# An eight-core FFN kernel: the first five weight blocks in a new order, the residual added on chip, the last two w2 loads issued by ScalarE

## The chip, the cores and the metric

The kernel runs on one Trainium2 chip, on all 8 cores. Each core computes one of the eight batches (512 tokens of width 2048) with the same program and its own x; no core talks to another. The metric is the device time of one execution in microseconds, that of the slowest core.

A core has five engines that run side by side and wait for each other by semaphores: TensorE (PE, matmul), VectorE (DVE), ScalarE (ACT), GpSimd (POOL), and SyncE (SP), which here only issues DMAs. Each engine takes its own instructions strictly in the order of its program. SBUF is the memory on chip; PSUM holds the results of matmuls in eight banks.

## The reference, cut to what matters

```python
def cond(x, weight, lora_A, lora_B_w, labeler_index):          # x: [8, 512, 2048]
    result = jnp.einsum('bsd,od->bso', x, weight)
    low = jnp.einsum('bsd,bdr->bsr', x, lora_A[labeler_index])  # rank 32, A chosen per batch
    return result + jnp.einsum('bsr,or->bso', low, lora_B_w) * 0.5

def ffn(y, weight):                                             # int8 by rows, both sides
    w_int8, w_scale = quantize_sym_int8(weight)                 # scale = max|row| / 127
    y_int8, y_scale = quantize_sym_int8(y)
    return (y_int8 @ w_int8.T) * y_scale * w_scale.T

out = x + ffn(cond(x, ...), ffn_weight)
```

## The kernel before, in words

The first product, y = cond(x), needs more than one half-precision pass, since its result is rounded to integers afterwards. So w and x are each split into a high and a low part, and each block of 128 output columns is the sum high·high + high·low + low·high. The 16 blocks of w (k = 0 to 15) arrive one by one (1 MB each, with 128 more columns for the LoRA matrix B). Blocks 0 to 2 (`EARLY`) are split in a 32-bit format (`w_early`, `early_high`, `early_low`), because x is still arriving in pieces; from block 3 on w and x are scaled by a power of two and split into f16 halves (`w_halves`, `x_halves`). The factor for x comes from a sum of |x| over the model width, which TensorE makes with a matrix of ones (`sum_sizes`, 16 matmuls into `sums_ps`) and VectorE turns into `factor` (`x_factors`).

For a block k from 3 on, ScalarE takes the maximum over its rows (`w_sum`; GpSimd combines the partitions, VectorE makes the factor in `w_scales`), ScalarE writes the high half (`w_high`), VectorE the low half (`w_low`), and both do the same for B (`b_high`, `b_low`). w lands in two slots (`w_raw`); a load waits until the block two before it has been split. TensorE's products of a block (`products`, 48 matmuls of 128x512 and one for LoRA, `lora_up`) go to one of four banks, which ScalarE (`take_y`) or, for blocks 0 to 2, VectorE (`take_early`) empties into y; VectorE keeps the largest |y| of each token (`y_largest`). The last three blocks are computed in two halves of the tokens, so there are 19 such units, u = 0 to 18.

The LoRA path: `lora_down` (32 matmuls with A), a copy by ScalarE (`low_parts`), a matmul that spreads the 32 ranks over four groups (`spread_low`), and `stack_low`, by which VectorE makes high and low parts of the result.

At the same time w2, the second weight, is turned to integers in 16 blocks (j = 0 to 15, 1 MB each, two slots `w2_raw`): VectorE reduces a block to maxima (`w2_largest`), GpSimd combines the partitions, VectorE makes the scales and the product (`w2_scales`), ScalarE rounds (`round_w2`). A load into a slot waits for `w2_scales` of the block two before.

When half of the tokens are done, TensorE turns the maxima (`turn_tops`), VectorE makes the scales (`half_scales`), TensorE spreads them (`spread_factors`), VectorE and ScalarE write y as integers (`quantise`, `y_to_ints`). The output phase has 16 units of 16 matmuls (128 tokens t by 512 columns q; t = 0, 1 of q = 0, 1 first, then t = 2, 3 of them, then q = 2, then q = 3), four banks in turn. Units of q = 3, the last four, need w2 blocks 12 to 15. VectorE scales each result (`finish`). For the first eight results GpSimd then adds x by a DMA that accumulates into the result (`add_x`), and SyncE stores when that has landed; for the last eight, the half of x that they need is loaded once (`x_again`, 4 x 512 KB) and VectorE adds it. The loads of w2 blocks 14 and 15 stand in SyncE's queue behind the third and the sixth store.

The order on every engine is written out by hand. In rows of the profile the buffer numbers are left out, so that w and w2, `w_raw` and `w2_raw`, `w_early`, `w_ints` (w2) and so on lose their digits; L275 is the load of a w block, L282 that of a w2 block, L306 of `x_again`, L316 a store, L352 an accumulating DMA.

## Time and profile before

| | before |
|---|---|
| median of 3 runs | 283.55 us (283.13 to 284.96) |
| profiled execution: own time, span of its slowest core (3) | 285.44 us, 283.2 us |
| spans of cores 0 to 7 | 279.8, 278.0, 280.8, 283.2, 275.9, 278.6, 278.5, 275.0 us |
| PE busy on core 3 | 257.5 us (91%) |
| DVE busy | 213.9 us (76%) |
| ACT busy | 144.9 us (51%) |
| chain that ended last, by engine | DVE 47%, PE 21%, issue 15%, DMA 9%, POOL 4% |
| HBM read, written | 43.25 MB, 4.19 MB |

The profile shows core 3, the slowest. PE being busy 91% does not say that it is the only bound: the chain that ended last runs mostly over VectorE. Times are from the start of the span.

### The profile page before, as it was taken

To read this page: it belongs to the slowest core of one execution; us is meant where nothing else is said; L and a number is where in the kernel's file an instruction comes from. 1 tells how busy PE (TensorE), PEld (TensorE's weight loads), DVE (VectorE), ACT (ScalarE), POOL (GpSimd) and SP (SyncE) were. 2 spreads that over 40 slices of the span, in tenths; PEclk is the share of its full clock that TensorE was granted. 3 is DMA by queue.
4 is the path that set the end of the run, shared out by engine and by line. 5 is a ranking of instruction groups with operands and counts; after the bars stand their busy time and mean duration, and the time that the engine had idled before them with its cause. 6 is when DMAs were issued, how large, how long until landed. Compare 5 with 4: busy or idle time off the path is not lost.

```text
span 283.2 us, 3248 instructions; the slowest of 8 cores (275.0 to 283.2 us)
## 1 busy us (share of the span) xinstructions
PE 257.5 (91%) x1277; PEld 144.7 (51%) x1277; DVE 213.9 (76%) x245; ACT 144.9 (51%) x152; POOL 36.4 (13%) x47
## 2 busy tenths in 40 slices
PE   8799999999999999999999999889999993950994
PEld 3477787854444444444444488768654441420341
DVE  1477499999699999999999999988399307318643
ACT  2899268564785786787677686228234200202000
POOL 0400000013021221201221110100006103100000
PEclk9899999999999999999999999979999997795698
DMA  7993522282647555755756644134375991970411
GB/s 127 389 326 105 216 98 61 99 305 87 239 162 283 187 219 207 265 189 176 289 185 213 216 148 148 27 124 150 71 226 57 171 245 53 100 266 0 150 74 74
DMA packets 11182, 47.65 MB, mean 168 GB/s; under 512 B 1376, under 2 KB 1376, under 8 KB 7328
## 3 DMA queue, kind: packets, MB, share of 16 engines
q1 hardware_dynamic: 9936, 45.09, 46.5%
q0 software_dynamic: 1232, 2.36, 7.1%
q8 instruction: 10, 0.16, 0.2%
q14 instruction: 4, 0.03, 0.0%
HBM read 43.25 MB, written 4.19 MB: 168 GB/s over the span
## 4 chain that ended last, share of the span: by engine, by line
DVE 47%; PE 21%; issue 15%; DMA 9%; POOL 4%; ACT 2%; SPq 1%; POOLq 0%; DVEq 0%
DVE w_halves L582 10%; DVE w_part L623 9%; PE bank L897 7%; DVE w_inverse L631 5%; DMA w_raw<-w 4%; DVE w_bytes L635 4%; DVE y_tops L618 3%; DMA result<-x 3%; DVE x_halves L563 3%; POOL w_scale L346 3%; DMA x_raw<-xt 3%; PE bank L790 3%; DVE x_raw L558 2%; PE bank L787 2%; PE bank L784 2%
## 5 line engine op out<-in xcount | busy, mean ns | idle before, releaser
L843 PE MATMUL bank<-x_halves,w_halves 128*128 128x512 f16 (+1 forms) x240 | 81.7, 340 | 0.0
L844 PE MATMUL bank<-x_halves,w_halves 128*128 128x512 f16 (+1 forms) x240 | 81.5, 340 | 0.0
L845 PE MATMUL bank<-x_halves,w_halves 128*128 128x512 f16 (+1 forms) x240 | 81.5, 339 | 0.0
L897 PE MATMUL bank<-w_ints,y_ints 128*128 128x512 bf16 x256 | 61.4, 404 | 16.0 <-DVE result L669 16.0
L430 ACT ACTIVATE w_ints<-w_bytes 128x2048 bf16<-128x2048 int8 x16 | 30.4, 1900 | 48.1 <-DVE w_bytes L635 48.1
L623 DVE TENSOR_REDUCE w_part<-w_raw 128x128 f32<-128x2048 f32 x16 | 36.4, 2278 | 23.7 <-DMA w_raw<-w 23.7
L897 PEld LDWEIGHTS bank<-w_ints,y_ints 128*128 128x128 bf16 x256 | 26.1, 103 | 50.1 <-issue 18.5
L635 DVE TENSOR_TENSOR w_bytes<-w_raw,w_inverse 128x2048 int8<-128x2048 f32 x16 | 36.7, 2292 | 0.6
L413 ACT ACTIVATE w_halves<-w_raw,w_factor 128x2048 f16<-128x2048 f32 x13 | 26.0, 2003 | 20.1 <-DVE w_factor L578 20.1
L843 PEld LDWEIGHTS bank<-x_halves,w_halves 128*128 128x128 f16 x240 | 23.7, 99 | 20.0 <-issue 2.3
L845 PEld LDWEIGHTS bank<-x_halves,w_halves 128*128 128x128 f16 x240 | 23.8, 99 | 18.4
L844 PEld LDWEIGHTS bank<-x_halves,w_halves 128*128 128x128 f16 x240 | 23.8, 99 | 17.2
L582 DVE SCALAR_TENSOR_TENSOR w_halves<-w_raw,w_factor,w_halves 128x2048 f16<-128x2048 f32 x13 | 30.5, 2346 | 2.1 <-ACT w_halves L413 2.1
L341 POOL PARTITION_ALL_REDUCE w_all<-w_top x13 | 14.4, 1110 | 101.7 <-ACT w_ints L408 59.4
L408 ACT ACTIVATE w_ints<-w_raw 128x2048 bf16<-128x2048 f32 x11 | 21.0, 1908 | 7.9 <-DMA w_raw<-w 7.7
L346 POOL PARTITION_ALL_REDUCE w_scale<-w_part x16 | 11.4, 710 | 87.3 <-DVE w_part L623 87.3
L669 DVE SCALAR_TENSOR_TENSOR result<-bank,y_scale,w_scale 128x512 f32<-128x512 f32 x16 | 11.7, 746 | 8.6 <-PE bank L897 8.6
L631 DVE RECIPROCAL w_inverse<-w_scale 128x128 f32<-128x128 f32 x16 | 15.3, 953 | 0.5
L389 ACT ACTIVATE x_halves<-x_raw 128x1024 f16<-128x1024 f32 x8 | 8.4, 1053 | 13.5 <-DVE x_raw L558 13.5
L424 ACT ACTIVATE abs_ps<-bank,w_unscale 128x512 f32<-128x512 f32 (+1 forms) x16 | 9.1, 567 | 9.5 <-PE bank L853 8.8
L513 DVE TENSOR_TENSOR early_low<-x_raw,early_high 128x1024 fp32r<-128x1024 f32 (+1 forms) x10 | 9.9, 1013 | 5.2 <-ACT early_high L382 5.2
L618 DVE TENSOR_TENSOR y_tops<-abs_ps,y_tops 128x512 f32<-128x512 f32 (+1 forms) x18 | 10.8, 602 | 3.8 <-ACT abs_ps L424 3.3
(91 smaller groups left out, 284.1 us busy)
## 6 DMA issues: line engine op xcount, KB each, us to landing
w_raw<-w SPq DMA_DIRECT2D x16, 1024.0 KB, 4.8
w_raw<-w SPq DMA_DIRECT2D x14, 1088.0 KB, 6.3
out<-result SPq DMA_DIRECT2D x16, 256.0 KB, 3.9
x_raw<-xt SPq DMA_DIRECT2D x6, 512.0 KB, 10.2
x_again<-x SPq DMA_DIRECT2D x4, 512.0 KB, 8.8
result<-x POOLq DMA_DIRECT2D x8, 256.0 KB, 7.6
w_raw<-w SPq DMA_DIRECT2D x6, 256.0 KB, 8.0
x_raw<-xt SPq DMA_DIRECT2D x4, 256.0 KB, 7.4
```

The lines of the kernel that those rows point to most:

```text
L346: nc.gpsimd.partition_all_reduce(w2_scale[:, j * P:(j + 1) * P], w2_part[:, j % 2, :], P, bass.bass_isa.ReduceOp.max).then_inc(w2_top_read ...
L408: copy(scratch(k), w_block(k).rearrange("p (c n) -> p c n", c=C), ACT.Abs, accum_out=w_top[:, k:k + 1]).then_inc(w_top_ready, 1)
L413: copy(half(k, 0), w_block(k), ACT.Copy, scale=w_factor[:, k:k + 1]).then_inc(w_high_ready, 1)
L430: copy(w2_ints[:, q, :, m * P:(m + 1) * P].rearrange("p (c l) n -> p c l n", l=2), w2_bytes[:, :, :, :].rearrange("p c n l -> p c l n"), A ...
L582: v.scalar_tensor_tensor(out=half(k, 1), in0=w_block(k), scalar=w_factor[:, k:k + 1], in1=half(k, 0), op0=ALU.mult, op1=ALU.subtract).then ...
L623: v.tensor_reduce(w2_part[:, j % 2, :], w2_raw[:, at, :, :, :].rearrange("p c n l -> p n c l"), AX_XY, ALU.max, apply_absolute_value=True) ...
L631: step(v.reciprocal(w2_inverse[:, j % 2, :], scale))
L635: v.tensor_tensor(w2_bytes[:, :, :, :], w2_raw[:, j % RAW_SLOTS, :, :, :], w2_inverse[:, j % 2, :].unsqueeze(1).unsqueeze(3).to_broadcast( ...
L843: mm(bank, wh[:, c, :], x_halves[:, 0, c, cols], start=c == 0, stop=False)
L844: mm(bank, wh[:, c, :], x_halves[:, 1, c, cols], start=False, stop=False)
L845: mm(bank, wl[:, c, :], x_halves[:, 0, c, cols], start=False, stop=False)
L897: last = mm(bank[:, :], y_ints[:, c, t * P:(t + 1) * P], w2_ints[:, q, c, :], start=c == 0, stop=c == C - 1)
```

## The change

At the start: 28 instead of 20 idle matmuls ahead of the first product; the sum of |x| is made in 32 columns at a time, into four groups of PSUM rows, then copied by ScalarE and summed over the groups by one more matmul; block 2 of w has its own buffer (`w_third`, `b_third`); the products of blocks 3 and 4 are interleaved (`by_x_high`, `by_x_low`); ScalarE makes the high part of the LoRA result; the orders of ScalarE and VectorE up to block 5 are new. In the middle: `take_y(15)`, `y_largest(15)` and `half_scales(0)` come earlier, `turn_tops(0)` three chunks later. At the end: all 16 results are added on VectorE from `x_again`, now 4 x 1 MB; there are no accumulating DMAs; ScalarE issues the loads of w2 blocks 14 and 15.

```diff
-    IDLE_TURNS = 20
+    IDLE_TURNS = 28
-        x_again = at("x_again", [P, NT, D // 2], F32, at_x)
+        x_again = at("x_again", [P, NT, D], F32, at_x)
...
+        def raw_slot(k):
+            return k if k < TOGETHER else (k - EARLY) % RAW_SLOTS
...
             def load_w(k):
-                sp.wait_ge(w_low_ready, w_count(k - RAW_SLOTS))
-                sp.wait_ge(b_ready, k - RAW_SLOTS + 1)
-                sp.dma_start(w_raw[:, k % RAW_SLOTS, :], w[k]).then_inc(w_loaded[k % RAW_SLOTS], DMA)
+                last = k - EARLY if k < EARLY + RAW_SLOTS else k - RAW_SLOTS
+                sp.wait_ge(w_low_ready, w_count(last))
+                sp.wait_ge(b_ready, last + 1)
+                sp.dma_start(w_raw[:, raw_slot(k), :], w[k]).then_inc(w_loaded[raw_slot(k)], DMA)
             def load_w2(j):
                 if j == 0:
-                    sp.wait_ge(low_spread, 1)
+                    sp.wait_ge(low_done, 1)
+                    sp.wait_ge(w_low_ready, w_count(EARLY - 1))
+                    sp.wait_ge(b_ready, EARLY)
...
             for n, (q, t) in enumerate(out_units):
-                if n == 3:
-                    load_w2(14)
-                elif n == 6:
-                    load_w2(15)
-                if n < ADDED:
-                    sp.wait_ge(result_added[n], DMA)
-                else:
-                    sp.wait_ge(result_ready, n - ADDED + 1)
+                sp.wait_ge(result_ready, n + 1)
...
+            def load_w2(j):                       # ScalarE
+                act.wait_ge(w2_scaled, j - RAW_SLOTS + 1)
+                act.dma_start(w2_raw[:, j % RAW_SLOTS, :, :, :], w2[j]).then_inc(w2_loaded[j % RAW_SLOTS], DMA)
...
+            act.wait_ge(x_partly_summed, 1)
+            copy(sum_parts[:, :], part_sums_ps[:, :], ACT.Copy, scale=1.0 / QUAD).then_inc(sum_parts_ready, 1)
             b_high(0)
             b_high(1)
...
             def take_early(u):
                 dve.wait_ge(y_done, u + 1)
+                dve.wait_ge(x_low_ready, u // CP + 1)
...
-                if n >= ADDED:
-                    cols = slice((q - NQ // 2) * BANK, (q - NQ // 2 + 1) * BANK)
...
+                dve.wait_ge(o_taken, n + 1)
+                dve.wait_ge(x_again_loaded[t], DMA)
+                v.tensor_tensor(result[:, n % RESULTS, :], result[:, n % RESULTS, :], x_again[:, t, cols], ALU.add
+                                ).then_inc(result_ready, 1)
...
             def sum_sizes(g):
                 for c in range(g * CG, (g + 1) * CG):
+                    rows = slice(c % QUADS * QUAD, (c % QUADS + 1) * QUAD)
...
-                    last = mm(sums_ps[:, :], ones[:, :], x_abs[:, c, :], start=c == 0, stop=c == C - 1)
+                    last = mm(part_sums_ps[rows, :], ones[:, 0:QUAD], x_abs[:, c, :], start=c < QUADS, stop=c >= C - QUADS)
+            def add_sums():
+                pe.wait_ge(sum_parts_ready, 1)
+                mm(sums_ps[:, :], ones[:, :], sum_parts[:, :], start=True, stop=True).then_inc(x_summed, 1)
...
             lora_down()
-            turn_unscales()
-            early_products(2, {4: spread_low, 12: early_up})
+            early_products(2, {1: turn_unscales, 4: spread_low, 13: early_up})
             lora_up(2)
-            arriving_products(3)
+            by_x_high(3, 0)
+            by_x_high(3, 1)
+            by_x_high(4, 0)
+            by_x_low(3)
             lora_up(3)
-            for u in range(4, UNITS):
-                products(u, {half_done[0]: {7: lambda: turn_tops(0)}, half_done[0] + 1: {2: lambda: spread_factors(0)}}.get(u))
+            by_x_low(4)
+            by_x_high(4, 1)
+            lora_up(4)
+            for u in range(5, UNITS):
+                products(u, {half_done[0]: {10: lambda: turn_tops(0)}, half_done[0] + 1: {2: lambda: spread_factors(0)}}.get(u))
```

VectorE, from the split of block 2 to that of block 3, before (x_raw is a scaling of x, x_halves a low part of x, w_early the split of block 2, the three small steps are `w_scales(3)`, low_stack is `stack_low`, w_halves is `w_low(3)`):

```order
L524 TENSOR_TENSOR w_early<-w_raw,w_early 128x2048
L573 TENSOR_SCALAR w_power<-w_all 128x1
L576 TENSOR_SCALAR w_unscale<-w_power 128x1
L578 RECIPROCAL w_factor<-w_unscale 128x1
L532 TENSOR_TENSOR b_stack<-w_raw,b_stack 64x128
L563 TENSOR_TENSOR x_halves<-x_raw,x_halves 128x1024
L558 TENSOR_TENSOR x_raw<-x_raw,factor 128x1024
L593 CAST low_stack<-spread_ps 128x512
L597 TENSOR_TENSOR low_stack<-spread_ps,low_stack 32x512 x2
L563 TENSOR_TENSOR x_halves<-x_raw,x_halves 128x1024
L558 TENSOR_TENSOR x_raw<-x_raw,factor 128x1024
L582 SCALAR_TENSOR_TENSOR w_halves_65<-w_raw,w_factor,w_halves_65 128x2048
```

The same stretch of VectorE in the change, from the first scalings of x on:

```order
L573 TENSOR_TENSOR x_raw<-x_raw,factor 128x1024 x3
L539 TENSOR_TENSOR w_early<-w_third,w_early 128x2048
L573 TENSOR_TENSOR x_raw<-x_raw,factor 128x1024
L610 TENSOR_TENSOR low_stack<-spread_ps,low_stack 32x512 x2
L573 TENSOR_TENSOR x_raw<-x_raw,factor 128x1024 x2
L588 TENSOR_SCALAR w_power<-w_all 128x1
L591 TENSOR_SCALAR w_unscale<-w_power 128x1
L593 RECIPROCAL w_factor<-w_unscale 128x1
L547 TENSOR_TENSOR b_stack<-b_third,b_stack 64x128
L573 TENSOR_TENSOR x_raw<-x_raw,factor 128x1024 x2
L597 SCALAR_TENSOR_TENSOR w_halves_63<-w_raw,w_factor,w_halves_63 128x2048
```

The low parts of x have left this stretch (all eight now stand behind the split of block 3), and `stack_low` stands directly behind the fourth scaling.

ScalarE, from the high half of block 4 on, in the change (w_ints with w_top is `w_sum`, here of blocks 5 and 6 and written to a scratch place; abs_ps from y is `take_y(0)` to `take_y(2)`):

```order
L411 ACTIVATE w_halves_64<-w_raw,w_factor 128x2048
L402 ACTIVATE b_stack<-w_raw,w_factor 128x128
L406 ACTIVATE w_ints,w_top<-w_raw 128x16x128
L411 ACTIVATE w_halves_65<-w_raw,w_factor 128x2048
L402 ACTIVATE b_stack<-w_raw,w_factor 128x128
L406 ACTIVATE w_ints,w_top<-w_raw 128x16x128
L419 ACTIVATE abs_ps<-y 128x512 x3
```

Before, the three `take_y` stood ahead of the high half of block 5; now that half and `w_sum(6)` stand ahead of them.

ScalarE at the end, in the change (w_ints from w_bytes is a rounding of w2, the first here that of block 12; the DMAs are w2 blocks 14 and 15):

```order
L438 ACTIVATE y_ints<-y 128x8x128 x4
L428 ACTIVATE w_ints<-w_bytes 128x16x128
L433 DMA w_raw<-w 128x2048
L428 ACTIVATE w_ints<-w_bytes 128x16x128
L433 DMA w_raw<-w 128x2048
L428 ACTIVATE w_ints<-w_bytes 128x16x128 x2
```

The two loads have moved from SyncE, where each stood behind stores, to a place behind one rounding each.

## Rows read from the trace of the kernel before

**Rows 1.** Waits: engine, line, waited for; us in total, times, longest.
```profile
PE bank L897 <- DVE result L669: 16.0, 2, 11.1
PE low_ps L876 <- DVE y_tops L618: 2.3, 1, 2.3
```

**Rows 2.** Chain that ended last, output phase: start us, us, what.
```profile
215.35 9.15 DMA result<-x
224.89 10.19 DMA w_raw<-w
```

**Rows 3.** VectorE's timeline: start us, us, line, operation; low halves of blocks 6, 15.
```profile
82.98 2.35 DVE L582 SCALAR_TENSOR_TENSOR w_halves<-w_raw,w_factor,w_halves 128x2048 f16<-128x2048 f32 x1
...
172.45 2.35 DVE L582 SCALAR_TENSOR_TENSOR w_halves<-w_raw,w_factor,w_halves 128x2048 f16<-128x2048 f32 x1
```

**Rows 4.** TensorE's timeline: lora_down's start and unit 14's end; core 1's lora_down.
```profile
37.36 0.39 PE L860 MATMUL low_ps<-early_high,a_stack 128*128 128x512 f32 x1
...
174.65 0.36 PE L853 MATMUL bank<-low_stack,b_stack 128*128 128x256 f32 x1
...
35.53 0.39 PE L860 MATMUL low_ps<-early_high,a_stack 128*128 128x512 f32 x1
```

**Rows 5.** Stretches: length, PE busy (count), granted clock, DMA share, GB/s; last: core 1.
```profile
0.00:9.00 9.00, 6.32 (x20) 1.00 0.77 176
9.00:14.40 5.40, 4.94 (x13) 0.74 1.04 398
186.00:188.00 2.00, 2.00 (x12) 0.50 0.27 111
...
9.00:14.40 5.40, 4.89 (x20) 1.00 1.04 360
```

**Rows 6.** Chain that ended last: eight summing matmuls.
```profile
33.04 1.76 PE abs_ps L811 x8
```

**Rows 7.** VectorE's timeline at the start.
```profile
25.48 2.36 DVE L513 TENSOR_TENSOR early_low<-x_raw,early_high 128x1024 fp32r<-128x1024 f32 x2 [0.26 <-ACT early_high L382]
...
31.46 1.23 DVE L587 TENSOR_TENSOR a_stack<-a_raw,a_stack 128x1024 fp32r<-128x1024 f32 x1
...
36.47 2.36 DVE L558 TENSOR_TENSOR x_raw<-x_raw,factor 128x1024 f32<-128x1024 f32 x2
...
65.05 2.34 DVE L582 SCALAR_TENSOR_TENSOR w_halves<-w_raw,w_factor,w_halves 128x2048 f16<-128x2048 f32 x1
```

**Rows 8.** ScalarE's timeline: LoRA copies and w_sum(6) of core 3; core 2's copies.
```profile
29.66 0.49 ACT L404 ACTIVATE b_stack<-w_raw 128x128 fp32r<-128x128 f32 x2
...
73.18 1.89 ACT L408 ACTIVATE w_ints<-w_raw 128x2048 bf16<-128x2048 f32 x1
...
33.22 0.49 ACT L404 ACTIVATE b_stack<-w_raw 128x128 fp32r<-128x128 f32 x2
```

**Rows 9.** SyncE's timeline: load of w block 6.
```profile
67.85 0.33 SPq L275 DMA_DIRECT2D w_raw<-w  x1
```

**Rows 10.** Stretches, all engines: busy (count), then granted clock, DMA share, GB/s.
```profile
216.00:225.00 9.00, 9.00 (x43) 4.09 (x42) 6.02 (x6) 1.91 (x1) 3.34 (x5) 1.00 0.98 136
230.00:234.00 4.00, 3.19 (x15) 1.27 (x13) 0.00 (x0) 0.00 (x0) 0.00 (x0) 1.00 0.91 331
242.00:244.00 2.00, 2.00 (x7) 0.75 (x6) 0.97 (x2) 1.65 (x1) 0.73 (x1) 0.57 0.99 85
```

**Rows 11.** VectorE's timeline in the output phase.
```profile
208.45 4.61 DVE L659 TENSOR_TENSOR y<-y,spread_ps 128x1024 int8<-128x1024 f32 x4
...
214.95 2.28 DVE L623 TENSOR_REDUCE w_part<-w_raw 128x128 f32<-128x2048 f32 x1
...
221.52 0.75 DVE L669 SCALAR_TENSOR_TENSOR result<-bank,y_scale,w_scale 128x512 f32<-128x512 f32 x1
...
276.36 0.69 DVE L676 TENSOR_TENSOR result<-result,x_again 128x512 f32<-128x512 f32 x1
279.81 0.69 DVE L676 TENSOR_TENSOR result<-result,x_again 128x512 f32<-128x512 f32 x1
```

More of the change, by code:

```diff
@@ L347, in w2_over_partitions @@
                                                bass.bass_isa.ReduceOp.max).then_inc(w2_top_ready, 1)
-            def add_x(n):
-                q, t = out_units[n]
-                pool.wait_ge(o_taken, n + 1)
-                nc.gpsimd.dma_start(result[:, n, :], x[t * P:(t + 1) * P, q * BANK:(q + 1) * BANK], accum_op=ALU.add
-                                    ).then_inc(result_added[n], DMA)
             for k in range(EARLY, LAG + 1):
@@ L469, in _ @@
             w_sum(5)
-            take_y(0)
-            take_y(1)
-            taken = 2
-            for k in range(LAG, NB):
+            w_high(5)
+            b_high(5)
+            w_sum(6)
+            taken = 0
+            while taken < done_with[LAG - SLOTS]:
+                take_y(taken)
+                taken += 1
+            for k in range(LAG + 1, NB):
                 while taken < done_with[k - SLOTS]:
@@ L486, in _ @@
             take_y(14)
+            take_y(15)
             round_w2(10)
-            take_y(15)
             take_y(16)
@@ L818, in turn_unscales, with by_x_high @@
                 for t in range(NT):
-                    last = mm(abs_ps[0][:, t:t + 1], unscale[:, t * P:(t + 1) * P], ident[:, 0:1], start=True, stop=True)
+                    last = mm(part_sums_ps[:, t:t + 1], unscale[:, t * P:(t + 1) * P], ident[:, 0:1], start=True, stop=True)
                 last.then_inc(unscale_turned, 1)
-            def arriving_products(k):
-                bank = banks[k][:, :]
-                wh, wl = (w_halves[k - EARLY][:, h, :, :] for h in range(2))
-                pe.wait_ge(w_low_ready, w_count(k))
+            def by_x_high(k, h):
+                if h == 0:
+                    if k >= BANKS:
+                        wait_y_taken(pe, k - BANKS)
+                    pe.wait_ge(w_high_ready, w_count(k))
+                else:
+                    pe.wait_ge(w_low_ready, w_count(k))
                 for c in range(C):
@@ L828, in arriving_products, with by_x_low @@
                         pe.wait_ge(x_high_ready, c // CP + 1)
-                    mm(bank, wh[:, c, :], x_halves[:, 0, c, :], start=c == 0, stop=False)
-                    mm(bank, wl[:, c, :], x_halves[:, 0, c, :], start=False, stop=False)
+                    mm(banks[k % BANKS][:, :], w_halves[k - EARLY][:, h, c, :], x_halves[:, 0, c, :],
+                       start=h == 0 and c == 0, stop=False)
+            def by_x_low(k):
                 for c in range(C):
```

126 lines of the change are left out of this document (62 added, 64 removed).

## The prediction, blind

> **What bounds the kernel now.** I read the waits of TensorE first, then the chain that ended last, then the timelines of VectorE and ScalarE around the places these two name. TensorE loses 16.0 us in two waits for a free bank in the output phase and 2.3 us in one wait for the maxima [rows 1]; elsewhere it runs without a gap from about 14 us on. Both long waits lead to one queue. VectorE stands at the reduction of a late w2 block (w2 blocks 14 and 15), and the chain shows why the block is late: an accumulating DMA takes 9.15 us, SyncE's store waits for it, and the load of block 14, queued behind the store, is issued only at 224.89 and lands 10.19 us later [rows 2]. Block 15 repeats this. So one bound is the order of SyncE's queue at the end.
>
> The second bound is VectorE in the middle. Its splitting of weight block k (w_low) comes every 9.94 us: from block 6 at 82.98 to block 15 at 172.45 [rows 3] it never waits for TensorE, which needs 10.6 us for a block. TensorE starts with block 15 at 174.9 [rows 4], when its split has ended at 174.8. The two arrive together; whatever delays VectorE's chain by block 6 comes back one for one at block 15.
>
> The profiled span is 283.2 us, its own time 285.44; 2.24 us lie around the span. The three plain runs have a median of 283.55, 1.9 us less than the profiled one. A measurement of this kernel tells about 1% from no change.
>
> **The start of TensorE.** Eight more idle turns bridge the gap ahead of the first product. On core 3 the granted clock was 0.74 in 9 to 14.4 us, after such a gap (1.2 GHz for part of it), on core 1 it stayed at 1.00, 2.4 GHz [rows 5], and core 1 starts the LoRA products (lora_down) at 35.53, core 3 at 37.36 [rows 4]. I take core 1's clock for all. Twenty turns took 6.3 us from 1.05 on [rows 5]; eight more at 0.22 end near 9 us, where the products begin, so they cost nothing. The 16 summing matmuls take 0.22 each, 1.76 for eight [rows 6], 3.5 in all. With 32 columns they may share the array four at a time. No row shows such a tile: between no sharing (3.5, plus 0.23 for the added sum) and full sharing (0.9 + 0.23) I take 1.4, a gain of 2.1, since the tiles write separate rows and depend on nothing of each other.
>
> The Trainium skill, TensorE: Matmul & The Clock Gate, section Measured speedup vs the span model, gives 2.38 for three column tiles; an estimate from it is 3.5 / 2.38 + 0.23 = 1.7 us, 0.3 more than my term. Against it stands the Trainium skill, TensorEngine Tiling (Array Packing), Key Properties: changing the tiling mode drains the array, and there are three changes each way; no run here shows that price.
>
> **What the start then waits for.** The last low part of x is ready at 27.8 [rows 7], so the sums end near 30.4 on core 3. ScalarE now copies the partial sums before it copies the two LoRA blocks, which moves these from 29.66 [rows 8] to 31.15. VectorE's low parts, spread and A (ending 3.03 after it: 31.46 + 1.23 [rows 7]) end at 34.2. lora_down therefore starts at 34.25: 3.1 earlier than before, not 4. The scaling of x on VectorE starts at 35.85 instead of 36.47, 0.6 earlier.
>
> Here the new order costs. In VectorE's queue stack_low stands right behind four scalings and the split of block 2, done at 42.6. It waits for 32 lora_down products (34.25 + 7.25 = 41.5), ScalarE's copy, ten products, the turning and spreading on TensorE (to 45.6), ScalarE's w_sum(3) and its new copy: 46.6. VectorE stands 4.0 us, and behind it wait four scalings of x; before, low x parts filled this time. From the first scaling to w_low(4) VectorE took 65.05 - 36.47 = 28.6 us with 0.4 of waiting [rows 7]. Now 28.0 (the copy of 0.7 went to ScalarE, one step of 0.55 came), 4.0, and 0.6 for the maximum of block 4: 35.85 + 32.6 = 68.4, 3.3 later.
>
> The split of block 4 frees the slot for block 6. Its load went out at 67.85 [rows 9], now at 71.1. ScalarE's w_sum(6) follows 5.3 us after at most (73.18 [rows 8]), and take_y(0) is now queued behind it: 76.2 + 1.9 + 0.6 = 78.7. VectorE, done with block 5 at 75.2, needs it for y_largest(0): 3.5 us more. Three maxima, one w2 reduction and its scales follow; w_low(6) starts at 87.4, 4.4 later than 82.98. TensorE reaches the fifth block at 75.6 instead of 79.2, but waits for block 6 from 86.2 to 89.75, and at block 15 again: 172.45 + 2.35 + 4.4 = 179.2 against 174.9, **4.3 us later**. The gain of the start is spent.
>
> The other moves in SyncE's queue cost nothing in this walk: w2 blocks 0 and 1 go out ahead of block 5, once VectorE has split the LoRA part of block 2 (51.2), and block 5 must wait for its slot until 56.2 in any case. Block 2 has a buffer of its own and is issued behind the last x, without a wait; it is needed at 31.7. Its 1.1 MB can hold up a neighbour core whose x is still on the way, by 3.3 us at the most (1.1 MB at the 331 GB/s of [rows 10]); I take 0, since it is queued behind x, and leave the rest to the high end.
>
> **The maxima.** take_y(15) and y_largest(15) move ahead of a rounding and a reduction, and turn_tops(0) comes three chunks later. The wait of 2.3 us goes; so does what the clock lost behind it, 0.50 in 186 to 188 and less beside it [rows 5], about 1.7. **Gain 4.0 us.** What is late next is y_largest(18), about 0.8 us in the first output unit. The y products end at 201.5, as before.
>
> **The output phase.** The accumulating DMAs leave GpSimd's queue and the stores' condition; SyncE's stores wait only for VectorE. x comes as 4 x 1 MB, issued at 201.6. Plain loads moved 331 GB/s in 230 to 234, where accumulating traffic had 136 [rows 10]: 4.2 MB in 13 us, the first MB by about 207, the last by 216. VectorE begins its results at 214.2 (before 213.0, behind quantise, 208.45 + 4.61 [rows 11]), so this is hidden; late x would cost one for one. Each result is 0.75 + 0.69, about 1.4 with overlap. A w2 block with its reduction, the wait for GpSimd and its scales, with one result step inside, is 221.52 - 214.95 = 6.6 [rows 11]. Up to the scales of block 15 VectorE has three of these and 9.6 us of results and adds: 214.2 + 29.3 = 243.5, rounded by 245.4. Block 14 is issued by ScalarE behind round_w2(12), about 217.3, needed at 227; block 15 at 227.4, needed at 237. The latter waits ask for nothing that the rounding ahead did not already have, so ScalarE stands behind neither. A load of this size landed within 5.3 in a quiet stretch (67.85 to 73.18 [rows 8, 9]), and that is hidden; the 10.2 of before would add 0.5 to 1.
>
> TensorE: 201.5, 0.8 wait, 0.8 turns and factors, 12 units of 3.45 (276.36 to 279.81 [rows 11]) = 244.5. It waits about 0.8 for block 15, then four units: 259.1. Result, add and store take 4.2 (the last add ends at 280.5 of 283.2): **263.3 us** of span on core 3.
>
> **The slowest core.** Core 2 starts those LoRA copies at 33.22, 3.56 later than core 3 [rows 8], because x arrives later. There the same walk gives lora_down at 36.85, 2.6 later, and so the end: 265.9. A stall of 2 to 4 us ahead of block 15 may bring the clock down once more, 1.7 (0 to 1.7, as after the 2.3 us wait): 267.6. With 2.24 around it 269.8; less the 1.9 of the profiled run, **268.0 us**.
>
> **Rivals.**
> *The start pays after all.* If VectorE's two waits do not appear (ScalarE early, block 6 landing sooner), 4.4 and the 1.7 of the clock go: 262. For it speaks that TensorE itself reaches the fifth block 3.6 earlier; against it, that both waits follow from the order in the queues and from durations in rows.
> *The transfers stay late.* The DMA share was 0.98 while block 14 landed in 10.2 us [rows 2, 10]. With twice the bytes of x on the way and stores between, landings of 15 us for blocks 14 and 15 would each add about 5: some 275. Against it: the accumulating transfers that filled that time are gone. The Trainium skill, DMA: Bandwidth & Descriptors, section Issuing engines are not separate DMA queues, says that transfers issued from ScalarE, SyncE and GpSimd share the same 16 engines and only issue time is saved; by that rule alone blocks 14 and 15 land as late as the engines are full. The trace agrees about the load, but the block's delay here was the wait ahead of its issue.
> *Slower than before.* x on chip is the new condition of every result. Between 242 and 244 the full engines moved 85 GB/s of accumulating traffic [rows 10]. At that rate 4.2 MB need 49 us, and the last tile (t = 3) lands near 251. The sixth result is the first to need it, at 229 in the walk above (214.2, three results 4.2, a block step 6.6 with an add 0.6, a result 1.4, a reduction 2.2); 22 us later everything ends, some 290. It decides from 15.5 us of delay on, that is below 97 GB/s. Against it: plain loads had 331.
> *The sums do not share the array*: lora_down and all behind it 1.0 later, 269.
>
> **How the numbers follow.** Forecast with the sums' variant (265 to 271): 0.56. Start pays: 0.22. Transfers late: 0.18. Slower: 0.02, and 0.02 for a cancelling of several. The low end reaches a little below the first rival, the high end up to the second: 261 to 274, which leaves out about half of each. Faster by over 1% (below 280.7): 0.96; within 1%: 0.02; slower: 0.02.
>
> **What would show it.** TensorE's waits: no bank wait above 2 us in the output phase, no wait at turn_tops(0), one of about 3.5 ahead of block 6, one of 2 to 4 ahead of block 15. VectorE: idle 4 us ahead of stack_low and 3.5 ahead of the first y_tops copy. Clock 1.00 on all cores in 9 to 14.4. Wrong would be: VectorE waiting for w2 or x behind 214 us, or w_low(6) near 83.

## The result, and the profile after

The changed kernel takes 270.63 us (median of 4 runs, 269.98 to 271.81), the kernel before 283.34 us beside it; the ratio is 0.9552, 95% interval 0.9494 to 0.9609. The prediction was 268.0 us, 261 to 274. The profiled execution took 270.53 us and its slowest core, core 7, spans 268.6 us (before 283.2, core 3). In the runs e5 to e11 below TensorE's granted clock was 0.89 to 0.97 on all cores, and in e12 0.89 on two to four of them, where the changed kernel has 0.98 to 0.99 (the kernel before took 296 to 304 us beside e5 to e11), so that no time of these eight is compared with 270.63.

Some lines of the page of the changed kernel: busy time and share of the engines; DMA issues (line's queue, count, KB each, median us to landing).

```profile
PE 254.1 (95%) x1286; PEld 141.9 (53%) x1286; DVE 218.3 (81%) x252; ACT 145.5 (54%) x154; POOL 25.5 (10%) x39
...
x_again<-x SPq DMA_DIRECT2D x4, 1024.0 KB, 11.7
...
w_raw<-w ACTq DMA_DIRECT2D x2, 1024.0 KB, 6.5
```

TensorE is busy for 254.1 us, about as long as before (257.5), in a span 14.6 us shorter. The last two w2 loads, of which that of block 14 landed 10.2 us after its issue and that of block 15 at most 7.9, now need 6.5.

TensorE's waits in the changed kernel, core 7, where [rows 1] had 16.0 and 2.3:

```profile
PE bank L862 <- DVE w_halves L597: 5.7, 2, 3.1
PE bank L789 <- ACT early_high L380: 2.0, 4, 0.8
...
PE bank L916 <- DVE result L683: 0.5, 1, 0.5
...
PE low_ps L895 <- DVE y_tops L632: 0.5, 1, 0.5
```

The 16 us of the output phase (`bank` for `result`) are 0.5, the wait for the maxima (`low_ps` for `y_tops`) is 0.5. A wait that was not there before stands at the top: 5.7 us in two waits for the low half of a weight block. In the kernel before VectorE itself stood behind the two late loads, as its longest wait on core 3 shows; in the changed kernel it has none for a DMA:

```profile
DVE w_part L623 <- DMA w_raw<-w: 23.7, 2, 12.8
```

VectorE's new waits, the same core:

```profile
DVE low_stack L610 <- ACT low_stack L465: 4.2, 1, 4.2
DVE y_tops L629 <- ACT abs_ps L419: 3.9, 1, 3.9
```

VectorE's timeline of core 7 (start us, us, line, operation, in brackets the wait ahead): `stack_low`, `y_largest(0)`, the low halves of blocks 6 and 15 (before at 82.98 and 172.45 on core 3, [rows 3]), the first result, the reduction of w2 block 15.

```profile
50.60 1.39 DVE L610 TENSOR_TENSOR low_stack<-spread_ps,low_stack 32x512 fp32r<-32x512 f32 x2 [4.15 <-ACT low_stack L465]
...
82.68 0.69 DVE L629 COPY y_tops<-abs_ps 128x512 f32<-128x512 f32 x1 [3.86 <-ACT abs_ps L419]
...
91.47 2.35 DVE L597 SCALAR_TENSOR_TENSOR w_halves<-w_raw,w_factor,w_halves 128x2048 f16<-128x2048 f32 x1
...
180.94 2.35 DVE L597 SCALAR_TENSOR_TENSOR w_halves<-w_raw,w_factor,w_halves 128x2048 f16<-128x2048 f32 x1
...
219.50 0.75 DVE L683 SCALAR_TENSOR_TENSOR result<-bank,y_scale,w_scale 128x512 f32<-128x512 f32 x1
...
241.88 2.28 DVE L637 TENSOR_REDUCE w_part<-w_raw 128x128 f32<-128x2048 f32 x1
```

The two waits of 4 us stand where the prediction put them. The split of block 6 starts at 91.47, that of block 15 at 180.94, nine periods of 9.94 later, as before. No row of the output phase has a wait for a DMA.

ScalarE's timeline, core 7: `w_sum(6)` with `take_y` right behind it, and the two w2 loads.

```profile
80.15 1.91 ACT L406 ACTIVATE w_ints<-w_raw 128x2048 bf16<-128x2048 f32 x1 [5.80 <-DMA w_raw<-w]
...
82.06 1.10 ACT L419 ACTIVATE abs_ps<-y 128x512 f32<-128x512 f32 x2
...
219.62 0.38 ACTq L433 DMA_DIRECT2D w_raw<-w  x1
...
230.81 0.34 ACTq L433 DMA_DIRECT2D w_raw<-w  x1
```

TensorE's timeline, core 7: the idle turns, the last eight summing matmuls with the groups of products around them, `lora_down`, and the first products of blocks 6 and 15.

```profile
1.05 8.49 PE L924 MATMUL spread_ps<-ones 128*128 128x512 bf16 x28 [1.05 <-DVE ones L691]
...
32.84 1.07 PE L797 MATMUL bank<-early_low,w_early 128*128 128x512 f32 x4
33.84 0.61 PE L820 MATMUL abs_ps<-x_abs,ones 128*32 128x512 bf16 x8
34.38 1.19 PE L789 MATMUL bank<-early_high,w_early 128*128 128x512 f32 x4
35.42 1.08 PE L792 MATMUL bank<-early_high,w_early 128*128 128x512 f32 x4
...
38.12 0.50 PE L879 MATMUL low_ps<-early_high,a_stack 128*128 128x512 f32 x1 [0.47 <-DVE a_stack L602]
...
93.96 0.38 PE L862 MATMUL bank<-x_halves,w_halves 128*128 128x512 f16 x1 [3.08 <-DVE w_halves L597]
...
183.44 0.37 PE L862 MATMUL bank<-x_halves,w_halves 128*128 128x256 f16 x1 [2.65 <-DVE w_halves L597]
```

From the start of the eight sums to the start of the next product 0.54 us pass (33.84 to 34.38), where [rows 6] had 1.76; what the sums cost in all is worked out further down. `lora_down` starts at 38.12 on the slowest core, no earlier than on the core that was latest before (38.04, core 2): on core 7 x itself arrives late.

### The profile page after: what moved, and what is told of

Read it like the earlier page. It is cut to its first block, busy times and chain, and to the rows that moved or that the text cites. A ratio compares the mean times of both kernels' runs of the same rounds, so it can differ in the third digit from the quotient of the medians.

```text
span 268.6 us, 3282 instructions; the slowest of 8 cores (263.5 to 268.6 us)
## 1 busy us (share of the span) xinstructions
PE 254.1 (95%) x1286; PEld 141.9 (53%) x1286; DVE 218.3 (81%) x252; ACT 145.5 (54%) x154; POOL 25.5 (10%) x39
## 4 chain that ended last, share of the span: by engine, by line
DVE 40%; PE 17%; issue 15%; DMA 14%; ACT 5%; SPq 4%; POOL 3%; POOLq 0%; DVEq 0%; ACTq 0%
DVE w_part L637 10%; DVE w_halves L597 10%; DMA x_raw<-xt 7%; PE bank L916 5%; DMA w_raw<-w 5%; DVE w_inverse L645 4%; POOL w_scale L358 3%; PE bank L862 3%; DVE y_tops L632 3%; DVE w_bytes L649 3%; PE low_ps L879 3%; PE bank L863 3%; PE bank L864 3%; DMA x_again<-x 2%; DVE result L683 2%
## 5 line engine op out<-in xcount | busy, mean ns | idle before, releaser
L862 PE MATMUL bank<-x_halves,w_halves 128*128 128x512 f16 (+1 forms) x224 | 76.3, 340 | 5.7 <-DVE w_halves L597 5.7
L864 PE MATMUL bank<-x_halves,w_halves 128*128 128x512 f16 (+1 forms) x224 | 76.1, 340 | 0.0
L863 PE MATMUL bank<-x_halves,w_halves 128*128 128x512 f16 (+1 forms) x224 | 76.0, 339 | 0.0
L916 PE MATMUL bank<-w_ints,y_ints 128*128 128x512 bf16 x256 | 55.9, 379 | 0.5 <-DVE result L683 0.5
L916 PEld LDWEIGHTS bank<-w_ints,y_ints 128*128 128x128 bf16 x256 | 24.9, 98 | 30.3 <-issue 1.0
L862 PEld LDWEIGHTS bank<-x_halves,w_halves 128*128 128x128 f16 x224 | 22.2, 99 | 24.2 <-issue 8.6
L864 PEld LDWEIGHTS bank<-x_halves,w_halves 128*128 128x128 f16 x224 | 22.3, 100 | 16.9 <-issue 0.8
L863 PEld LDWEIGHTS bank<-x_halves,w_halves 128*128 128x128 f16 x224 | 22.3, 100 | 15.9 <-issue 0.8
L353 POOL PARTITION_ALL_REDUCE w_all<-w_top x13 | 11.6, 891 | 110.8 <-ACT w_ints L406 64.7
L846 PE MATMUL bank<-x_halves,w_halves 128*128 128x512 f16 x64 | 14.2, 379 | 0.0
L380 ACT ACTIVATE early_high<-x_raw 128x1024 fp32r<-128x1024 f32 (+1 forms) x10 | 8.8, 885 | 8.8 <-DMA x_raw<-xt 8.5
```

The source lines that it names most:

```text
L862: mm(bank, wh[:, c, :], x_halves[:, 0, c, cols], start=c == 0, stop=False)
L863: mm(bank, wh[:, c, :], x_halves[:, 1, c, cols], start=False, stop=False)
L864: mm(bank, wl[:, c, :], x_halves[:, 0, c, cols], start=False, stop=False)
L916: last = mm(bank[:, :], y_ints[:, c, t * P:(t + 1) * P], w2_ints[:, q, c, :], start=c == 0, stop=c == C - 1)
```

## The experiments

Two theories are tried against each other first. The prediction's is that VectorE's two new waits eat what the new start gains. Its rival is that the start pays, and that the 12.7 us include its gain. Then the parts of the end are tried one by one.

**e1: the old start with the new middle and end.** The kernel before, with these edits alone (shortened):

```diff
-            y_largest(14); w2_largest(11); y_largest(15); half_scales(0)
+            y_largest(14); y_largest(15); half_scales(0); w2_largest(11)
-            take_y(14); round_w2(10); take_y(15); take_y(16)
+            take_y(14); take_y(15); round_w2(10); take_y(16)
-  products(u, {half_done[0]: {7: lambda: turn_tops(0)}, ...
+  products(u, {half_done[0]: {10: lambda: turn_tops(0)}, ...
   and the whole new output phase (x_again 4 x 1 MB, no add_x, load_w2(14), load_w2(15) by ScalarE)
```

> The kernel before, with its own start up to the fifth block, and with the change's order around the maxima and its output phase. Theory (the new start gives nothing at the end, because VectorE's two new waits bring the split of block 6 later): VectorE splits block 6 at 81 to 84.5 us and block 15 at 172 to 174.5 as in the kernel before, instead of 180.9 in the changed kernel, so the maxima and the output phase end earlier: about 262 to 265 us against 270.6. Rival (the new start pays, the whole gain of 12.7 us is made up of it too): 272 us or more, that is slower than the changed kernel.

Measured: 262.25 us (262.16 to 262.64), ratio 0.9244 (0.9186 to 0.9302). VectorE's timeline of its slowest core, core 6, the low halves of blocks 6 and 15:

```profile
85.06 2.35 DVE L565 SCALAR_TENSOR_TENSOR w_halves<-w_raw,w_factor,w_halves 128x2048 f16<-128x2048 f32 x1
...
174.53 2.34 DVE L565 SCALAR_TENSOR_TENSOR w_halves<-w_raw,w_factor,w_halves 128x2048 f16<-128x2048 f32 x1
```

The rival falls: the new start does not pay, it costs 8.4 us. Without it, the same end reaches 262.25. Over the cores block 6 is split at 83.1 to 85.1, a little past the 84.5 of the theory, and the time lies at the low end of its range.

**e2: the changed kernel with `take_y` ahead of `w_sum(6)`** on ScalarE.

```diff
-            w_sum(6)
             taken = 0
             while taken < done_with[LAG - SLOTS]:
                 take_y(taken)
                 taken += 1
+            w_sum(6)
```

> The changed kernel, with ScalarE's emptying of the banks of blocks 0 to 2 (take_y) put ahead of w_sum(6), so that it no longer stands behind the wait for the load of block 6. Theory: VectorE's wait of 3.9 us at the first maximum of y goes, the split of block 6 starts at about 87.5 instead of 91.5 us, and because VectorE then needs 9.94 us for each block up to block 15, the end comes 3.5 to 4 us earlier: 266.6 to 267.2 us. Rival (this wait is covered by the load of block 6, or block 6 is late for another reason): the wait moves to w_scales(6) or to the split itself, and the time stays within 1 us of 270.6.

Measured: 266.82 us (266.65 to 267.04), 3.8 less than the changed kernel. The wait at the first `y_tops` copy is gone from VectorE's list; the other remains, and TensorE's wait ahead of a block is now a single one, at block 15 (waits of VectorE and of TensorE, core 0):

```profile
DVE low_stack L610 <- ACT low_stack L465: 4.2, 1, 4.2
```

```profile
PE bank L862 <- DVE w_halves L597: 3.9, 1, 3.9
```

Over the eight cores the split of block 6 starts at 86.0 in the mean, after 89.5: 3.5 us for a wait of 3.4 to 3.9. A queue order on ScalarE, an engine that is busy 54%, was worth 3.8 us.

**e3: the changed kernel with work in the wait ahead of `stack_low`** (edit shortened). VectorE makes all scalings of x ahead of it, and the low parts of x that TensorE needs next between the steps behind it; the split of block 4 goes ahead of `w_scales(5)`.

```diff
             early_w_low(2)
-            x_scale(3)
+            for n in range(3, PIECES):
+                x_scale(n)
             stack_low()
-            x_scale(4)
-            x_scale(5)
...
+            x_low(0)
+            x_low(1)
             w_low(3)
...
-            w_scales(5)
             w_low(4)
             b_low(4)
+            w_scales(5)
```

> The changed kernel, with all scalings of x ahead of stack_low on VectorE, and low parts of x between the other steps, so that the wait ahead of stack_low has work in it. Theory: the wait of 4.2 us ahead of stack_low shrinks to below 0.5 us, the splits of blocks 3 and 4 come about 4 us earlier, so does the load of block 6, and the end: 266 to 267 us. Rival (TensorE's own early products, which get their low parts of x in another order, are the bound there): TensorE shows new waits at the products of blocks 3 and 4, and the time stays within 1 us of 270.6.

Measured: 265.58 us (264.51 to 267.88), 5.05 less than the changed kernel and a little below the range of the theory. `low_stack` has left VectorE's list of waits, and that at `y_tops` is smaller (core 4, the slowest):

```profile
DVE y_tops L629 <- ACT abs_ps L419: 2.3, 1, 2.3
```

That is why it gives more than the 4.2 us of its own wait: the split of block 4, which frees the slot for block 6, comes 5.4 us ahead of that of block 5 instead of 4.1, so the load of block 6 has a start on `y_largest(0)`, and part of the second wait goes too. Over the eight cores the split of block 6 starts 4.6 us earlier in the mean; the rest of the 5.05 us lies behind it, in the clock (below). TensorE has no wait at the products of blocks 3 and 4.

**e4: both edits.**

> The edits of the two runs before together: neither wait of VectorE. Theory (each wait delays VectorE's chain one for one, and VectorE's chain sets when block 15 can start): the split of block 6 at about 83.5 us, 7.9 earlier; TensorE then waits less than 1 us ahead of blocks 6 and 15, and the time is 262 to 264 us. Rival (after 4 us TensorE's own 10.6 us a block take over as the bound): about 266 us, no better than either edit alone.

Measured: 261.81 us (261.29 to 262.27), ratio 0.9226 (0.9165 to 0.9286), a little better than the range of the theory. It is 8.8 us below the changed kernel; the 0.4 us by which it is below e1 are less than the spread of either (261.29 to 262.27 and 262.16 to 262.64). TensorE's whole list of waits on core 1, the slowest, and VectorE's split of block 6:

```profile
PE bank L789 <- ACT early_high L380: 2.3, 4, 1.1
PE spread_ps L924 <- DVE ones L691: 1.0, 1, 1.0
PE bank L916 <- DVE result L683: 0.5, 1, 0.5
PE low_ps L895 <- DVE y_tops L632: 0.5, 1, 0.5
PE low_ps L879 <- DVE a_stack L602: 0.4, 1, 0.4
```

```profile
84.50 2.35 DVE L597 SCALAR_TENSOR_TENSOR w_halves<-w_raw,w_factor,w_halves 128x2048 f16<-128x2048 f32 x1
```

Behind the 1.0 us ahead of the idle turns no wait for VectorE above 0.5 us is left on this core (0.8 on core 2). From the first LoRA product to the end every core takes 221.2 to 221.5 us, so that the core that reaches this product last, core 1 at 38.85 us, ends last. The two waits together were the whole price of the new start. Without them block 6 is split 2.1 us earlier than in e1 in the mean of the cores, and the mean span is 1.3 us shorter; in the time, which the slowest core sets, this can't be told from noise.

One number runs through these four runs: the time from the start of `w_low(6)`, the split of block 6, to the end of a core's span. In e1 it is 175.5 to 175.7 us on every core, in e4 175.5 to 175.8. In the changed kernel it is 175.5 and 175.7 on cores 4 and 5, and 177.0 to 178.5 on the others; in e2 it is 177.1 to 178.8, in e3 175.6 to 177.4.

| kernel | us | mean span of the cores | mean start of `w_low(6)` |
|---|---|---|---|
| before | 283.3 | 277.6 | 83.0 |
| e1, old start, new middle and end | 262.25 | 259.2 | 84.2 |
| the changed kernel | 270.63 | 266.6 | 89.5 |
| e2, first wait left, second gone | 266.82 | 263.5 | 86.0 |
| e3, first wait gone | 265.58 | 261.3 | 84.9 |
| e4, both gone | 261.81 | 257.9 | 82.1 |

(Spans: all executions, those of the kernel before from the runs beside e1 without the one of 308.2 us; w_low(6): the profiled one.)

The difference behind `w_low(6)` is the clock. Windows of the changed kernel on cores 2 and 4 (length, busy time and count of TensorE, of its weight loads, VectorE, ScalarE, GpSimd, then granted clock, DMA share, GB/s):

```profile
175.00:185.00 10.00, 5.67 (x30) 4.01 (x28) 9.36 (x9) 4.39 (x7) 0.71 (x1) 0.69 0.29 107
...
175.00:185.00 10.00, 7.14 (x66) 6.28 (x64) 9.41 (x11) 6.73 (x9) 0.71 (x1) 1.00 0.30 107
```

Both start with block 15 92.0 us behind `w_low(6)`. Core 2, with 0.69 in this window (1.2 GHz for part of it) around a wait of 4.3 us, ends 178.5 us after `w_low(6)`; core 4, with 1.00 (2.4 GHz) around a wait of 2.9, 175.5. So what the clock loses behind this wait costs up to 3.0 us more, and on two cores of eight nothing.

**e5 and e9: the accumulating DMAs back, the w2 loads still by ScalarE** (e9 repeats e5; edit shortened, `x_again` is again 4 x 512 KB).

```diff
+            def add_x(n):                         # GpSimd, for the first eight results
+                pool.wait_ge(o_taken, n + 1)
+                nc.gpsimd.dma_start(result[:, n, :], x[...], accum_op=ALU.add).then_inc(result_added[n], DMA)
             for n, (q, t) in enumerate(out_units):
-                sp.wait_ge(result_ready, n + 1)
+                sp.wait_ge(result_added[n], DMA) if n < ADDED else sp.wait_ge(result_ready, n - ADDED + 1)
```

> The changed kernel with the accumulating DMAs back for the first eight results (issued by GpSimd at the places where they stood before, the stores wait for them, x_again again 4 x 512 KB); the loads of w2 blocks 14 and 15 stay in ScalarE's queue. Theory (the 16 us of TensorE's waits came from the place of the two loads behind these stores in SyncE's queue): the loads go out at about 220 and 230 us, no wait for a bank above 2 us, 270 to 272 us against 270.6. Rival (the accumulating DMAs themselves were the cause, by filling the DMA engines at 75 to 136 GB/s while the loads are on the way): the two loads land 10 us or more after their issue, TensorE waits again for a bank, 276 us or more.

> The kernel of the run e5 once more, since every run beside it, those of the kernel before too, had a lower clock of TensorE (0.90 on one die) that none of the earlier runs had. The changed kernel with the accumulating DMAs back for the first eight results, the loads of w2 blocks 14 and 15 still issued by ScalarE. Theory (the place of the two loads behind the stores was the cause): no wait for a bank above 2 us, 270 to 272 us against 270.6. Rival (the accumulating DMAs themselves delay the loads' transfers): the loads land 10 us or more after their issue, TensorE waits for a bank, 276 us or more.

Measured: 284.99 us (the kernel before beside it 304.45) and 283.70 (302.58); these times decide nothing against 270.63. The traces still say what waits for what. In e5 and e9 no core's list has a wait of TensorE for a result's bank. On core 6 of e9 TensorE is busy without a gap, at a granted clock of 1.00, through the stretch in which [rows 1, 2] had the two long waits (windows, TensorE: length, busy and count, clock, DMA share, GB/s):

```profile
216.00:230.00 14.00, 14.00 (x67) 1.00 0.56 128
230.00:245.00 15.00, 15.00 (x71) 1.00 1.06 271
```

The page of e9, DMA issues:

```profile
w_raw<-w ACTq DMA_DIRECT2D x2, 1024.0 KB, 7.7
result<-x POOLq DMA_DIRECT2D x8, 256.0 KB, 8.1
```

An accumulating DMA of 256 KB still takes 8.1 us, and the loads of blocks 14 and 15, beside these, land in 7.7 instead of 6.5. VectorE waits for them 0.7 us at the most, since nothing holds back their issue. The length of the output phase can be read on the cores whose clock was 0.99 or 1.00 in 205 to 265 us, 0 to 3 in e5 and 4 to 7 in e9: from TensorE's first product of that phase to the end of the span they take 60.6 to 61.3 us. The cores of the changed kernel take 61.2 to 61.8, those of the kernel before 75.4 to 81.9. So the accumulating DMAs by themselves cost nothing here, and the rival falls; the time of the whole kernel at this clock stays open.

**e6 and e10: x added by VectorE, the w2 loads back in SyncE's queue** behind the third and sixth store (e10 repeats e6).

```diff
             for n, (q, t) in enumerate(out_units):
+                if n == 3:
+                    load_w2(14)
+                elif n == 6:
+                    load_w2(15)
                 sp.wait_ge(result_ready, n + 1)
```

> The changed kernel, x added by VectorE, but the loads of w2 blocks 14 and 15 back in SyncE's queue behind the third and the sixth store. Theory (the place in SyncE's queue did harm only because the stores waited for accumulating DMAs): the third store goes out at about 223 us, so block 14 is loaded some 4 us later than by ScalarE and block 15 some 5 us later; the time grows by 0 to 2 us, to at most 272.6. Rival (the place behind the stores is harmful with any store): TensorE's waits for a bank come back, 8 us or more, 278 us or more.

> The kernel of the run e6 once more, for the same reason. The changed kernel, x added by VectorE, with the loads of w2 blocks 14 and 15 in SyncE's queue behind the third and the sixth store. Theory (that place did harm only because these stores waited for accumulating DMAs): 270.6 to 272.6 us, TensorE's waits for a bank below 2 us each. Rival (the place behind any store is harmful): waits for a bank of 8 us or more, 278 us or more. From the run e6: where TensorE is late, block 15 landed 0.6 us late for VectorE, so 1 to 2 us are the likelier part of the theory's range.

Measured: 284.56 and 284.11 us. TensorE waits for a result's bank once on four cores of each, for 1.0 to 2.4 us in e6 and 0.2 to 0.8 in e10. SyncE's timeline of e10, core 7, around the two loads, then the wait there:

```profile
225.17 3.11 SPq L332 DMA_DIRECT2D out<-result  x3
228.34 0.42 SPq L298 DMA_DIRECT2D w_raw<-w  x1
231.53 8.76 SPq L332 DMA_DIRECT2D out<-result  x3
240.32 0.43 SPq L298 DMA_DIRECT2D w_raw<-w  x1
```

```profile
DVE w_part L639 <- DMA w_raw<-w: 0.2, 1, 0.2
```

The three stores go out within 3.1 us, so the load behind them does too, and VectorE waits 0.2 us for it (1.8 at the most in e6, on core 3). From the first product of the output phase to the end, cores 0 to 2 of e6 and 4 to 7 of e10, with a clock of 0.99 or 1.00, take 61.3 to 62.5 us; core 3 of e6, with the wait of 2.4 us and a clock of 0.97, takes 65.2. So it takes both, the order in SyncE's queue and stores that wait for accumulating DMAs, to make the 16 us; either edit alone takes the long waits away. Against ScalarE's queue SyncE's costs about 1 us or less on these seven cores and 3.7 on the eighth. The time of the whole kernel at this clock stays open.

**e7: the changed kernel with the old order around the maxima.**

```diff
-            take_y(15); round_w2(10)
+            round_w2(10); take_y(15)
-            y_largest(15); half_scales(0); w2_largest(11)
+            w2_largest(11); y_largest(15); half_scales(0)
-            {half_done[0]: {10: lambda: turn_tops(0)}, ...
+            {half_done[0]: {7: lambda: turn_tops(0)}, ...
```

> The changed kernel with the order around the maxima as in the kernel before (round_w2(10) ahead of take_y(15), the reduction of w2 block 11 ahead of y_largest(15) and half_scales(0), turn_tops(0) at the seventh chunk). Theory (gain of 4.0 us: 2.3 of TensorE's wait and about 1.7 of lower clock behind it): a wait of 2 us or more at turn_tops(0) is back, and the time is 272.5 to 275 us. Rival (VectorE is behind TensorE by then in the changed kernel, and has the same work to do in either order): within 1 us of 270.6.

Measured: 284.62 us, with the kernel before at 304.45. TensorE, at a mean clock of 0.90 to 0.97, waits for no maximum on any core, so the run tells nothing of the maxima: an order that takes away a wait of TensorE can't be seen where TensorE comes too late to wait.

**e8, e11 and e12: the kernel before with the new output phase alone**; it differs from e1 in the maxima only (e11 and e12 repeat e8).

> The kernel before with the change's output phase alone (x added by VectorE, loads of w2 blocks 14 and 15 by ScalarE); start and maxima as before. The run with the old start, the new maxima and the new output phase took 262.25 us. Theory (the output phase gains TensorE's 16 us of bank waits, the maxima 4 us): 265.5 to 268 us, with the wait of 2.3 us at turn_tops(0) still there. Rival (the maxima's gain is only the wait, or less): 263 to 264.7 us.

> The kernel of the run e8 once more, for the same reason as e9: the kernel before with the change's output phase alone; start and maxima as before. With the old start, the new maxima and the new output phase it took 262.25 us (run e1), which leaves this run to tell what the maxima's order brings. Theory (the maxima gain 4.0 us: TensorE's wait of 2.3 us at turn_tops(0) and about 1.7 of lower clock behind it): 265.5 to 268 us. Rival (only the wait, or less): 263 to 264.7 us.

> The kernel of the runs e8 and e11 a third time: there TensorE's clock was 0.89 to 0.94 on all cores, so TensorE was late everywhere and no wait at turn_tops(0) could show. The kernel before with the change's output phase alone; start and maxima as before; the run e1 differs from it in the maxima alone and took 262.25 us. Where the clock is as in the first runs (0.99), theory (the maxima gain 4.0 us: TensorE's wait of 2.3 us at turn_tops(0) and about 1.7 of lower clock behind it): 265.5 to 268 us. Rival (only the wait, or less): 263 to 264.7 us. Where the clock is low again: no wait at turn_tops(0), and a ratio to the kernel before of about 0.94, as in e11.

Measured: e8 285.60 us and e11 277.22, without a wait at `turn_tops(0)`; e11 takes 0.9395 (0.9327 to 0.9464) of the time of the kernel before beside it, so the new output phase pays at that clock too. In e12 two cores of the profiled execution had a clock of 0.89, and such cores set the time (286.64); cores 2 to 7 had 0.98 to 1.00 and can be read. On each of these six TensorE waits 2.3 us at `turn_tops(0)`; here TensorE's timeline on core 2, and the window behind the wait on cores 2 and 7 (TensorE: busy, granted clock, DMA share, GB/s):

```profile
186.30 0.69 PE L857 MATMUL low_ps<-ident,y_tops 128*128 128x128 f32 x2 [2.29 <-DVE y_tops L601]
```

```profile
186.00:188.00 2.00, 1.70 (x8) 0.55 0.86 360
...
186.00:188.00 2.00, 2.00 (x21) 1.00 0.00 0
```

From w_low(6) to the end cores 4, 6 and 7, with 1.00 in 182 to 188, take 177.5 to 177.6 us, cores 2, 3 and 5, with a clock below 1.00, 179.0 to 179.2. In e1 all take 175.5 to 175.7. So, by this one profile, the order of the maxima is worth 2.0 us where the clock holds and 3.5 where it falls. On the time, the theory's range can't be tested; the slowest of the cores with a clock of 0.98 and above end at 263.1 to 264.3 in the six executions, those of e1 at 260.3 to 260.8.

## Why the prediction was right, and where it was off

The forecast was 2.6 us low. Its mechanisms were those of the traces; four terms of its sum were mis-sized: the sums, the maxima, the arrival of x on the slowest core, and the deduction of 1.9 us.

- **The idle turns: as predicted.** They ended near 9 us (the first product starts at 9.19), and the granted clock in 9 to 14.4 us is 1.00 on all eight cores. Over all the profiles it is 1.00 on 71 of 72 cores with the new start and on 19 of 40 with the old.
- **The sums: they share the array, but the term was mis-sized.** The last eight sums of the kernel before on core 3, with the groups of products around them:

```profile
31.97 1.07 PE L790 MATMUL bank<-early_low,w_early 128*128 128x512 f32 x4
32.88 1.90 PE L811 MATMUL abs_ps<-x_abs,ones 128*128 128x512 bf16 x8
34.43 1.27 PE L784 MATMUL bank<-early_high,w_early 128*128 128x512 f32 x4
35.54 1.08 PE L787 MATMUL bank<-early_high,w_early 128*128 128x512 f32 x4
```

  A group of four products takes 0.91 us from its start to the next start. From 31.97 to 35.54 two of them leave 1.75 us for the eight sums; from 32.84 to 35.42 in the changed kernel they leave 0.76. In the same way the two earlier groups of four sums cost 0.89 each before and 0.54 to 0.55 now. With the added sum, about 0.2, this makes 2.1 us for all where the term said 1.4, so the gain is about 1.4 us instead of 2.1. The step from four sums to eight costs 0.21, one full-width matmul's time, so four column tiles share the array fully; the 0.33 that is left of each group goes at the changes between the two shapes, part of it ahead of the sums and behind them (1.00 and 1.04 from start to start, instead of 0.91). The estimate from the Trainium skill, TensorE: Matmul & The Clock Gate, section Measured speedup vs the span model, was 1.7 in all and nearer than the term. The trace agrees with the Trainium skill, TensorEngine Tiling (Array Packing), Key Properties, by which a change of tiling mode drains the array: the 0.33 us are what the two changes around a group cost here. On core 7 TensorE waits for x between the groups, so that most of this 0.7 us can stay hidden there.
- **VectorE's two waits: as predicted, and they decide.** 4.0 was 4.2, 3.5 was 3.9 (by the walk's own addends, 71.1 + 5.3 = 76.4, it should have said 3.7); TensorE's waits, 3.5 ahead of block 6 and 2 to 4 ahead of block 15, were 3.1 and 2.65. The second is shorter than the 4.3 by which the split comes late, because on core 7 the clock already fell behind the first (0.89 in 85 to 100 us); on cores 0, 2 and 6, where it did not, the second wait is 4.3 to 4.4. e1 to e4 show that these two waits are what the start's gain goes into.
- **The slowest core: mis-sized.** The step took core 2's x of the kernel before, and "I take 0" for the hold-up of a neighbour's x by the load of block 2's own buffer. `lora_down` came at 38.12 instead of 36.85, w_low(6) at 91.47 instead of 90.0. The last low part of x ends at 32.55 on core 7, at 31.40 on the latest core before: 1.15 of the 1.3 us are x's arrival. TensorE there no longer lags behind x; it waits for it. Windows of TensorE (length, busy and count, clock, DMA share, GB/s), changed kernel, core 7, and the kernel before, core 2:

```profile
14.40:24.00 9.60, 8.51 (x37) 1.00 1.04 303
```

```profile
14.40:24.00 9.60, 9.53 (x41) 0.97 0.98 285
```

  On core 7 TensorE stands idle for 1.1 of these 9.6 us, while the DMA engines are full in either kernel (a share of 1.04 and 0.98). In the nine profiles with the new start the last low part of x ends at 31.6 to 33.0 on the latest core, 32.3 in the mean, in the five with the old one at 31.0 to 32.1, 31.5 in the mean. That the load of block 2, now queued directly behind x on every core, makes these 0.8 us fits this, but the ranges overlap and it wasn't tried by itself.
- **The maxima: right in mechanism, a little high.** 4.0 was 2.0 to 3.5: the wait is 2.3 us on every core that could be read, but 2.0 of it counts at the end, and the clock's 1.7 is 1.5 and is lost on three cores of six. In the kernel before, too, the clock stays at 1.00 in 182 to 188 us on cores 0, 2 and 5.
- **The output phase: as predicted, but for 0.8 us.** No bank wait is above 0.5, none is for w2 or x (the walk had TensorE wait 0.8 for block 15), and the w2 loads are issued at 219.62 and 230.81 and land in 6.5. The first result comes at 219.50 on core 7, 5.3 later than the walk for core 3: `w_low(6)` is 4.1 later than the walk's 87.4, and the clock takes the rest ahead of block 15.
- **The sum.** The walk's span of 267.6 came out at 268.6. The clock drop ahead of block 15, counted as 1.7 on the slowest core, is 1.5 there (177.1 instead of 175.6 from w_low(6)). The deduction of 1.9 us, by which the profiled execution before lay above the median, did not recur: the profiled one took 270.53, the median is 270.63. With 1.0 more of span, this 1.9 back and 0.3 less around the span (1.93 instead of 2.24), 268.0 becomes 270.6.
- **The rivals.** *The start pays after all* had 262 us if the two waits don't appear: e4, which removes them, takes 261.81. That is luck in part, since the walk priced the waits at 6.1 us (4.4 and 1.7) and they cost 8.8. *The transfers stay late* had landings of 15 us for w2, which were 6.5; the DMA share of 0.98 that it names belongs to 216 to 225 us, ahead of block 14's load, and while that was on its way 230 to 234 has 0.91 at 331 GB/s [rows 10]. *Slower* had x arriving at 85 GB/s: the four loads of x land 6.6 to 15.2 us after their issue, which starts at 207.30, and no add waits for them. *The sums do not share the array* is refuted by the rows above.

## What to carry to other kernels

An earlier start of one engine is worth only what the engine that feeds it can follow: walk the feeding engine's queue up to the next place where the two meet, and look there for an instruction that waits in front of others that could run. Here two such places, both a matter of the order in one queue, cost 8.8 us. And where a long wait leads to a late load, ask what stands ahead of the load in its queue before asking how fast it is carried.

## What the runs showed of the hardware that was not expected

- With the changes between the two shapes counted, eight sums in 32 columns of the array cost 0.76 us and eight full-width ones 1.75, four cost 0.54 and 0.89, each sum with its full stream of 512 columns. One pass of four column tiles takes 0.21 us, and the two changes around a group cost 0.33 us, whether it holds four sums or eight.
- A wait of about the same length brings TensorE's clock down on some cores and not on others. In the changed kernel cores 1, 3 and 7 wait 2.65 us ahead of block 15 and have 0.83 to 0.91 in 175 to 185 us, cores 4 and 5 wait 2.9 and keep 1.00; in e12 the clock falls behind 2.3 us on three cores of six.
- Eight accumulating DMAs of 256 KB, 8.1 us each, beside two loads of 1 MB lengthened the landing of these from 6.5 to 7.7 us in e9, and the output phase not at all. What made the loads late before was mainly the wait ahead of their issue.
